# Contiguous staging in DRAM, four weight chunks in flight and a new order of VectorE work in a transformer layer

**Profiler page.** The page is one execution under the profiler, slowest core; times in us unless marked ns, Lnnn a source line. Parts: engine busy times, 40 slices in busy tenths (PEclk is TensorE's granted clock), DMA queues, the critical chain, the costliest instruction groups (busy, mean ns, idle before and its releaser), DMA issues.

```text
span 2112.2 us, 42923 instructions; the slowest of 8 cores (2098.2 to 2112.2 us)
## 1 busy us (share of the span) xinstructions
PE 2034.1 (96%) x17876; PEld 976.0 (46%) x17888; DVE 790.3 (37%) x986; ACT 1910.5 (90%) x2098; POOL 115.6 (5%) x118
## 2 busy tenths in 40 slices
PE   3999899989999999999999999999999999999998
PEld 1454444444445555444445554444345454444453
DVE  1344344545585556522332222223322232223402
ACT  0699889989999999999999999999999999999630
POOL 0000110000020000010210000010200000001100
PEclk9999999999999999999999999999999999999999
DMA  9854684565755455452411113233301112333277
GB/s 167 172 146 116 114 187 116 131 99 152 206 161 160 134 155 174 162 185 95 111 36 56 46 46 96 91 131 115 61 28 54 46 51 91 109 119 104 66 226 267
DMA packets 119857, 252.50 MB, mean 120 GB/s; under 512 B 51696, under 2 KB 51952, under 8 KB 118768
## 3 DMA queue, kind: packets, MB, share of 16 engines
q1 hardware_dynamic: 115200, 228.78, 38.1%
q0 software_dynamic: 4464, 20.97, 5.2%
HBM read 222.45 MB, written 35.65 MB: 122 GB/s over the span
## 4 chain that ended last, share of the span: by engine, by line
PE 76%; ACT 10%; DMA 6%; issue 4%; DVE 3%; another core or an unknown queue 0%; POOL 0%; SPq 0%; DVEq 0%; POOLq 0%; ACTq 0%
PE psO L792 33%; PE psF L684 21%; ACT PT L829 10%; PE psS L773 8%; PE psS L769 8%; PE psS L730 4%; DMA Wv_sb<-Wv 2%; PE psF L730 2%; DMA gscr<-gacc 1%; DVE rec L994 1%; DMA grow<-gscr 1%; DMA ring<-wq 1%; DMA wq<-qout 1%; DMA Wch<-W 1%; PE psS L748 0%
## 5 line engine op out<-in xcount | busy, mean ns | idle before, releaser
L829 ACT ACTIVATE PT<-psS 128x1024 bf16<-128x1024 f32 x2048 | 1885.6, 1058 | 96.0 <-PE psS L773 89.7
L792 PE MATMUL psO<-PT,V 64*128 64x512 bf16 x8192 | 1296.9, 378 | 7.4 <-DVE o_sb L983 7.1
L769 PE MATMUL psS<-Q,K 64*128 64x512 bf16 x2048 | 772.6, 377 | 18.5 <-ACT PT L829 15.6
L773 PE MATMUL psS<-Q,K 64*128 64x512 bf16 x2048 | 772.4, 377 | 0.0
L792 PEld LDWEIGHTS psO<-PT,V 64*128 64x128 bf16 x8192 | 437.7, 94 | 461.9 <-PE psO L792 96.6
L769 PEld LDWEIGHTS psS<-Q,K 64*128 64x128 bf16 x2048 | 191.2, 93 | 226.5 <-ACT PT L829 142.4
L684 PE MATMUL psF<-x1T,ring 64*128 64x512 bf16 x1536 | 270.3, 376 | 0.1
L684 PE MATMUL psF<-ring,hT 64*128 64x512 bf16 x1536 | 260.2, 376 | 1.2 <-DMA ring<-wq 0.7
L773 PEld LDWEIGHTS psS<-Q,K 64*128 64x128 bf16 x2048 | 191.3, 93 | 52.2 <-issue 0.6
L994 DVE RECIPROCAL rec<-o_sb 64x128 f32<-64x128 f32 x248 | 209.2, 904 | 4.5
L882 DVE TENSOR_SCALAR hT<-psF,b1c 128x512 bf16<-128x512 f32 x96 | 67.7, 746 | 321.5 <-PE psF L684 321.5
(11 more groups left out here) (73 smaller groups left out, 787.9 us busy)
## 6 DMA issues: line engine op xcount, KB each, us to landing
ring<-wq SPq DMA_DIRECT2D x200, 512.0 KB, 3.6
Wch<-W SPq DMA_DIRECT2D x128, 512.0 KB, 5.6
wq<-qout SPq DMA_DIRECT2D x64, 256.0 KB, 5.4
Q<-qs SPq DMA_DIRECT2D x64, 128.0 KB, 3.7
x<-x POOLq DMA_DIRECT2D x16, 512.0 KB, 6.6
y<-x SPq DMA_DIRECT2D x14, 512.0 KB, 3.6
xT<-xT POOLq DMA_DIRECT2D x4, 1024.0 KB, 35.0
qs<-stg SPq DMA_DIRECT2D x32, 128.0 KB, 3.3
```

Of the source, the lines that this page charges most:

```text
L769: mm = e.matmul(psS[:, at:at + 512], K[0:64, g * 128:g * 128 + 128], Q[0:64, q:q + 512], start=True, stop=True, tile_position=(0, 0))
L773: e.matmul(psS[:, at + 512:at + 1024], K[64:128, g * 128:g * 128 + 128], Q[64:128, q:q + 512], start=True, stop=True, tile_position=(64, 0 ...
L792: return e.matmul(psO[:, half * 512:half * 512 + 512], V[lo:lo + 64, v:v + 128], PT[lo:lo + 64, at:at + 512], start=(g == 0 and first and ...
L829: e.activation(PT[:, (s % PTR) * 1024:(s % PTR) * 1024 + 1024], psS[:, (s % 2) * 1024:(s % 2) * 1024 + 1024], AF.Exp, scale=SOFT_SCALE)._w ...
```

**Starting point.**

| | before |
|---|---|
| time, median of 3 runs | 2113.61 us (2110.22 to 2115.84) |
| profiled execution: its time, its span | 2113.83 us, 2112.2 us |
| spans of the eight cores | 2098.2 to 2112.2 us |
| TensorE busy (matmuls) | 2034.1 us, 96% |
| ScalarE busy; of it the exponentials (line 829, 2,048 of them) | 1910.5 us, 90%; 1885.6 us |
| VectorE busy | 790.3 us, 37% |
| ScalarE busy between 480 and 580 us | 100.00 of 100 us |
| DMA, mean over the span | 120 GB/s, 252.50 MB |
| DMA share, 180 to 280 us and 2020 to 2112 us | 0.58 and 0.75 |

**Computes.**

```python
Q = (x @ Wq + bq) / sqrt(1024);  K = x @ Wk + bk;  V = x @ Wv + bv
Qr = transpose(Q.reshape(B * 16, 64, L), (0, 2, 1));  Kr = K.reshape(B * 16, 64, L)
Vr = transpose(V.reshape(B * 16, 64, L), (0, 2, 1))
a = (softmax(Qr @ Kr) @ Vr).reshape(B, L, D)
x = layernorm(x + a @ Wo + bo)
quantize(W) = clip(round(W / (mean(abs(W)) + 1e-5)), -1, 1)
h = relu(x @ quantize(W1).T + b1)
y = layernorm(x + h @ quantize(W2).T + b2)
```

**Modification.**

- The staging tensors of Q, K and V and the stored weights get one more dimension, so that each load or store of a head or chunk touches one run of addresses; the host lays out W1, W2 and Wo to match. A ring chunk is now two pieces of 1,024 elements for each partition, where it was one of 2,048.
- Four weight chunks (CR) are loaded ahead instead of three. The PT ring (PTR), which the plan also reads, has ten slots instead of twelve.
- The sum of absolute values is fetched and used later: THR_LAG is 60 steps instead of 30.
- GpSimd adds the output bias of a later block at other points of the plan.
- VectorE takes the sums of a pair before it normalizes, and a layer norm waits up to two steps for such sums to go first.

```diff
-PTR = 12
+PTR = 10
-CR = 3
+CR = 4
-THR_LAG = 30
+THR_LAG = 60
...
+NORM_OF = {next((t for t in range(s + NORM_LAG, s + NORM_LAG + 3) if t in SUMS_TAKEN), s + NORM_LAG): G
+           for s, G in ENDS.items()}
...
-    wq1h = dram("wq1", [16, 128, 2048], BF16, "Internal")
-    qsh = dram("qs", [NB, 64, 8192], BF16, "Internal")
-    ksh = dram("ks", [NB, 128, 4096], BF16, "Internal")
-    vsh = dram("vs", [NB, 128, 4096], BF16, "Internal")
+    wq1h = dram("wq1", [32, 128, 1024], BF16, "Internal")
+    qsh = dram("qs", [NB, 8, 64, 1024], BF16, "Internal")
+    ksh = dram("ks", [NB, 4, 128, 1024], BF16, "Internal")
+    vsh = dram("vs", [NB, 8, 128, 512], BF16, "Internal")
...
                     if kind == "f2" and i % 2 == 1:
                         load_x1(h + 1, i - 1)
                         load_x1(h + 1, i)
-                        add_bo(h + 1, i - 1)
-                        add_bo(h + 1, i)
+                    if kind == "f2" and i == 2:
+                        add_bo(h + 1, 0)
+                        add_bo(h + 1, 1)
+                    if kind == "o" and h >= 1 and i == 1:
+                        add_bo(h, 2)
+                        add_bo(h, 3)
...
-                                AP(qsh, h * 524288 + j * 1024, [[8192, 64], [1, 1024]])).then_inc(sQ[p % QR], 16)
+                                AP(qsh, (8 * h + j) * 65536, [[1024, 64], [1, 1024]])).then_inc(sQ[p % QR], 16)
...
-                            AP(ksh, h * 524288 + m * 1024, [[4096, 128], [1, 1024]])).then_inc(sK[m], 16)
+                            AP(ksh, (4 * h + m) * 131072, [[1024, 128], [1, 1024]])).then_inc(sK[m], 16)
...
-                                AP(vsh, h * 524288 + j * 64, [[4096, 128], [512, 8], [1, 64]])).then_inc(sV[m], 16)
+                                AP(vsh, h * 524288 + j * 64, [[512, 128], [65536, 8], [1, 64]])).then_inc(sV[m], 16)
...
-                    e.dma_start(ring[c % WR][:, :], AP(wq1h, i * 262144, [[2048, 128], [1, 2048]])
+                    e.dma_start(ring[c % WR][:, :], AP(wq1h, i * 262144, [[1024, 128], [131072, 2], [1, 1024]])
...
-                            AP(src, (i % 32 // 2) * 262144 + (i % 2) * 1024, [[2048, 128], [1, 1024]])
+                            AP(src, (i % 32) * 131072, [[1024, 128], [1, 1024]])
...
-                if s - NORM_LAG in ENDS:
-                    normalize(ENDS[s - NORM_LAG])
                 if s in SUMS_TAKEN and SUMS_TAKEN[s] < NB * NP - 1:
                     take_sums(SUMS_TAKEN[s])
+                if s in NORM_OF:
+                    normalize(NORM_OF[s])
```

More of the change, by code:

```diff
@@ L243, in build_nc @@
     xth = dram("xT", [NB, 128, 4096])
-    wh = {k: dram(n, [128, 8192]) for k, n in (("q", "Wq"), ("k", "Wk"), ("v", "Wv"), ("o", "Wo"))}
+    wh = {k: dram(n, [128, 8192]) for k, n in (("q", "Wq"), ("k", "Wk"), ("v", "Wv"))}
+    woh = dram("Wo", [8, 128, 1024])
     bqh, bkh, boh, b2h = (dram(n, [1024]) for n in ("bq", "bk", "bo", "b2"))
     bvh, b1h = dram("bv", [128, 8]), dram("b1", [128, 32])
-    w1h, w2h = dram("W1", [16, 128, 2048]), dram("W2", [16, 128, 2048])
+    w1h, w2h = dram("W1", [32, 128, 1024]), dram("W2", [32, 128, 1024])
     yh = dram("y", [2048, 1024], kind="ExternalOutput")
-    wq1h = dram("wq1", [16, 128, 2048], BF16, "Internal")
-    wq2h = dram("wq2", [16, 128, 2048], BF16, "Internal")
-    qsh = dram("qs", [NB, 64, 8192], BF16, "Internal")
-    ksh = dram("ks", [NB, 128, 4096], BF16, "Internal")
-    vsh = dram("vs", [NB, 128, 4096], BF16, "Internal")
+    wq1h = dram("wq1", [32, 128, 1024], BF16, "Internal")
+    wq2h = dram("wq2", [32, 128, 1024], BF16, "Internal")
+    qsh = dram("qs", [NB, 8, 64, 1024], BF16, "Internal")
+    ksh = dram("ks", [NB, 4, 128, 1024], BF16, "Internal")
+    vsh = dram("vs", [NB, 8, 128, 512], BF16, "Internal")
     gscrh = dram("gscr", [256], F32, "Internal")
@@ L418, in _ @@
                         e.dma_start(Wo[:, m * 1024:m * 1024 + 1024],
-                                    AP(wh["o"], m * 1024, [[8192, 128], [1, 1024]])).then_inc(sW["o"], 16)
+                                    AP(woh, m * 131072, [[1024, 128], [1, 1024]])).then_inc(sW["o"], 16)
                     if kind == "q" and h == 1:
@@ L450, in store_stage @@
                 if kind == "v":
-                    e.dma_start(AP(vsh, h * 524288 + m * 1024, [[4096, 128], [1, 1024]]),
+                    e.dma_start(AP(vsh, (8 * h + 2 * m) * 65536, [[512, 128], [65536, 2], [1, 512]]),
                                 stg[:, at:at + 1024]).then_inc(sStg[n % SR], 16)
@@ L454, in store_stage @@
                 if kind == "k":
-                    e.dma_start(AP(ksh, h * 524288 + m * 1024, [[4096, 128], [1, 1024]]),
+                    e.dma_start(AP(ksh, (4 * h + m) * 131072, [[1024, 128], [1, 1024]]),
                                 stg[:, at:at + 1024]).then_inc(sStg[n % SR], 16)
@@ L458, in store_stage @@
                 for par in range(2):
-                    e.dma_start(AP(qsh, h * 524288 + (2 * m + par) * 1024, [[8192, 64], [1, 1024]]),
+                    e.dma_start(AP(qsh, (8 * h + 2 * m + par) * 65536, [[1024, 64], [1, 1024]]),
                                 stg[64 * par:64 * par + 64, at:at + 1024]).then_inc(sStg[n % SR], 16)
@@ L500, in load_chunk @@
                 if i < 16:
-                    e.dma_start(ring[c % WR][:, :], AP(wq1h, i * 262144, [[2048, 128], [1, 2048]])
+                    e.dma_start(ring[c % WR][:, :], AP(wq1h, i * 262144, [[1024, 128], [131072, 2], [1, 1024]])
                                 ).then_inc(sRing[c % WR], 16)
                 else:
-                    e.dma_start(ring[c % WR][:, :], AP(wq2h, (i - 16) * 262144, [[2048, 128], [1, 2048]])
+                    e.dma_start(ring[c % WR][:, :], AP(wq2h, (i - 16) * 262144, [[1024, 128], [131072, 2], [1, 1024]])
                                 ).then_inc(sRing[c % WR], 16)
@@ L518, in prep_store @@
                 dst = wq1h if i % 64 < 32 else wq2h
-                e.dma_start(AP(dst, (i % 32 // 2) * 262144 + (i % 2) * 1024, [[2048, 128], [1, 1024]]),
+                e.dma_start(AP(dst, (i % 32) * 131072, [[1024, 128], [1, 1024]]),
                             qout[:, (i % OR) * 1024:(i % OR) * 1024 + 1024]).then_inc(sQw[i % OR], 16)
@@ L1029, in _ @@
             p = NB * NP - 1
-            for G in ENDS.values():
-                if FILL_AT[G][-1] + NORM_LAG >= TOTAL + 2:
+            for s, G in NORM_OF.items():
+                if s >= TOTAL + 2:
                     normalize(G)
@@ L1070 @@
     com = dict(
-        Wq=rows(L0_attn_Wq), Wk=rows(L0_attn_Wk), Wv=rows(L0_attn_Wv), Wo=rows(L0_attn_Wo),
+        Wq=rows(L0_attn_Wq), Wk=rows(L0_attn_Wk), Wv=rows(L0_attn_Wv), Wo=f32(f32(L0_attn_Wo).reshape(8, 128, 1024)),
         bq=f32(L0_attn_bq), bk=f32(L0_attn_bk), bo=f32(L0_attn_bo), b2=f32(L0_ffn_b2),
         bv=f32(f32(L0_attn_bv).reshape(8, 128).T), b1=f32(f32(L0_ffn_b1).reshape(32, 128).T),
-        W1=f32(f32(L0_ffn_W1).reshape(16, 2, 128, 8, 128).transpose(0, 4, 1, 3, 2).reshape(16, 128, 2048)),
-        W2=f32(f32(L0_ffn_W2).reshape(2, 512, 8, 4, 128).transpose(0, 2, 4, 3, 1).reshape(16, 128, 2048)),
+        W1=f32(f32(L0_ffn_W1).reshape(32, 128, 8, 128).transpose(0, 3, 2, 1).reshape(32, 128, 1024)),
+        W2=f32(f32(L0_ffn_W2).reshape(2, 512, 16, 2, 128).transpose(0, 2, 4, 3, 1).reshape(32, 128, 1024)),
     )
```

**After the run.** Change in run time: -0.46%.

The kernel after takes 2103.93 us (median of 5 runs, 2101.97 to 2104.65), the kernel before 2113.61 us. The ratio is 0.9954, with a 95% interval from 0.994 to 0.9969: 9.7 us less.

A forecast was written before the change was run, and what follows sets the result against it. ScalarE was taken as the limit for most of the span, its exponentials busy 1885.6 us. From 2113.6 us, minus 5, 4 and 2, plus 1, came 2103.6 us; the forecast was 2103 us, range 2091 to 2118.

The forecast's parts named there:

- The place: From 180 to 480 us, where ScalarE idles 22.4 us, 16.4 of it waiting for scores; little to win elsewhere.
- 5 us for the sum: Early span: the longer threshold lag removes VectorE's 5.2 us wait for the returned sum, gaining 5 us.
- 4 us for the chunks: Early span: fourth chunk and contiguous runs remove perhaps half of VectorE's 15.8 us of weight chunk waits, gaining 4 us.
- 2 us for lighter queues and the unresolved wait: Early span: lighter queues and part of a 5.8 us wait the trace does not resolve, gaining 2 us together.
- 1 us lost by the smaller ring: PT ring from twelve slots to ten, though ScalarE waited for no free slot: 1 us charged.
- Nothing elsewhere: Outside the early idle time no gain: late transfers are hidden, and none shows where ScalarE is full.
- Nothing in the tail: Tail: 40 ring chunk loads become two pieces of 2 KB each; nothing charged in the likeliest case.
- the way to lose that was named: Tail: if each of 40 split loads came 0.4 us later, 16 us added, kernel ending near 2120 us.

**Why the prediction was right, and where its terms were not.**

The kernel became 9.7 us faster, 2103.9 us, where 2103 had been forecast. The place was right in the main: the gain is time in which ScalarE, the engine that limits most of the kernel, stood still, most of it between 180 and 480 us. In the profiled executions the slowest core became 11.2 us shorter, and 9.3 us of that are idle time of ScalarE from 75 to 1940 us (26.9 to 17.6 us), 6.5 us of it between 180 and 480 us.

The main cause: twice, near 240 and 430 us in the kernel before, a store of 128 values of 4 bytes (the partial sums of the absolute weights) goes along with a choke of the DMA queues. On the slowest core they move 8 to 33 GB/s for 13 us at the first store and 12 to 127 GB/s for as long at the second, and weight chunks, the returned sum and something that the profile does not resolve arrive late. Most of ScalarE's early idle time (180 to 480 us) in the kernel before, 15.7 us on the average core, comes from this: with the sums stored in rows of 512 bytes instead (the wide store), and nothing else changed but that the threshold becomes approximate, the kernel before took 2096.3 us, and 2.1 us of early idle time were left. The change leaves the store as it is and makes the rest of the kernel lose less to it (4.0 us on the average core). With the wide store the kernel after took 2092.6 us, with 2.7 us of idle time on its worst core; so where the choke is gone from both kernels, the change is worth 3.7 us and not 9.7.

Which part of the change does how much is shown only in part. Done alone on the kernel before, the new layouts saved 5.5 us and the longer lag (the sum is used 60 steps on instead of 30) 3.8 us; a PT ring of ten cost 3 us. Taken back one at a time from the kernel after, lag, fourth chunk and layouts each left the time at a ratio of 0.993 to 0.995 to before, against 0.9954: no one of them is needed for the time once the others are there. In each of these kernels the slowest core still stands still 13 to 17 us, mostly behind the same store.

The Trainium skill, "DMA: Bandwidth & Descriptors", section "Specifications", says that a transfer under 512 bytes does not reach line rate, since the engine then reads, modifies and writes. The traces agree in the direction (8.8 to 23.06 us for the first store of 128 values of 4 bytes, 3.3 to 4.3 us for 128 rows of 512 bytes); they do not show the reading and writing back, and that everything else in the queues is late along with it is this case's measurement.

Point by point:

- 5 us for the sum. Close: the lag alone is worth 3.8 us. But the wait for the sum was taken for a cause by itself. It is in part a result of the choke: 3.7 to 10.2 us long on the cores of the kernel before, 2.1 to 3.8 us with the wide store. With the lag alone that wait went, but those for chunks rose to 17 to 23 us and 12.3 us of early idle time were left.
- 4 us for the chunks, by the fourth chunk and the runs of addresses together. For the fourth chunk too large: with three instead of four on the kernel after, VectorE waited up to 15.4 us for them, but ScalarE's early idle time was larger by only 1.7 us, and the time not longer (ratio 0.9932).
- 2 us for lighter queues and the unresolved wait. Too small for the layouts, which brought 5.5 us alone, though the prediction had put a part of what they do under the chunks. With them the same traffic took a DMA share of 0.54 to 0.60 instead of 0.61 to 0.67 from 75 to 180 us. The unresolved wait, 5.8 us on the slowest core before and counted as partly gained, is still there, 6.4 us long, and a second one of 5.6 us has come.
- 1 us lost by the smaller ring, since ScalarE waited for no free slot. The reason looked at the wrong place. The ring's size goes into the plan. With ten slots alone the early idle time fell from 15.7 to 9.0 us, but a layer norm that waits for GpSimd came ahead of a due sum, which cost ScalarE 10 us in one piece near 1040 us: 3 us lost in all. In the kernel after the late idle time (480 to 1940 us) is 1.6 us instead of 13.2 us. The later bias and the new order, to which the prediction gave nothing beyond the early stage, are what is left to explain this; they were not run by themselves.
- Nothing elsewhere. On the slowest core 2.8 us of the idle time that went lie outside 180 to 480 us.
- Nothing in the tail, where each load becomes two pieces of 2 KB. Right within 2 us. The loads land in 6.0 instead of 5.5 us, as in the way to lose that was named, but the stretch behind the last exponential is 130.2 us on average against 129.2, not 16 us longer.

So the total came out within 1 us partly by luck. The terms were added up as if each removed a wait of its own, while lag, layouts and ring all lessen what one choke costs, so that their prices do not add; the lag and the fourth chunk were set too high, the layouts too low, and most of what the ring costs late in the kernel, and its repair, was left out.

Not settled in full: what the unresolved waits are. They end as the queues recover, and are gone on all eight cores with the wide store. The Trainium skill, "Runtime: NRT & Kernel Launch", section "Instruction fetch mechanics", says that a sequencer fetches its instructions in blocks of 16 KiB through a DMA queue of its own. The profile's instruction queue fits that (142 packets, 2.33 MB, 16.4 KB each). For TensorE's wait near 246 us the packets in the traces bear it out. On core 0 of the kernel after they start at 188.1, 202.4 and 216.3 us, and the next not before 246.8 us; with the wide store (core 5) they keep coming, at 205.6, 220.5, 233.3 and 247.7 us. The late packet has landed at 247.7 us, and TensorE starts again at 249.15 us. In the kernel after and the four others whose store goes out near 226 us without being widened, TensorE has 31 such waits of over 1 us between 230 and 260 us, and every one ends 0.9 to 2.0 us behind a packet of this queue. In the kernel before the store goes out some 10 us later, the packet near 232 us is in time, and there is no such wait. Which engine's instructions a packet holds, the traces do not say. The waits of ScalarE and TensorE near 415 us follow no such packet as closely (6.6 us on core 0), so for these the cause stays open.

**What to carry to other kernels.**

Several waits in one stretch, on different engines and for different transfers, can have one source: look at the DMA view there in narrow slices, for a time in which the engines are busy and move little, and at the smallest transfer issued just before. Measure such a source by itself; here it was worth 16 us on the kernel before, more than the whole change. And where the metric is the slowest of several cores, a part that helps most cores can leave the time as it was, so compare idle time on every core, not the times alone.

**What was not expected of the hardware.**

- A store of 512 bytes in pieces of 4 landed after 8.8 to 23.06 us, and on the slowest core the rate of all 16 DMA engines lay at 8 to 33 GB/s for 13 us; loads of 512 KB issued around it took 22 to 25 us instead of 5.6. A store of 64 KB in rows of 512 bytes at the same place landed after 3.3 to 4.3 us, without this.
- Making runs of 2 KB and 4 KB adjacent in DRAM, with the same bytes in the same pieces, took about an eighth off the DMA engines' busy share from 75 to 180 us (0.642 to 0.565 on average over the kernels with either layout).
- TensorE stood still for up to 6.2 us where a packet of the instruction queue came late, and went on 0.9 to 2.0 us behind it.
